# Bias table first, key buffers zeroed on GpSimd, and three row groups projected inside the attention loop

**Profiler page.** The page is one execution under the profiler, slowest core; times in us unless marked ns, Lnnn a source line. Parts: engine busy times, 40 slices in busy tenths (PEclk is TensorE's granted clock), DMA queues, the critical chain, the costliest instruction groups (busy, mean ns, idle before and its releaser), DMA issues.

```text
span 207.8 us, 6414 instructions
## 1 busy us (share of the span) xinstructions
PE 179.5 (86%) x2560; PEld 137.0 (66%) x2560; DVE 153.2 (74%) x408; ACT 113.3 (55%) x222; POOL 61.4 (30%) x121
## 2 busy tenths in 40 slices
PE   3692799989998999998999998999998835899981
PEld 2370376767776777776777765686783525799981
DVE  6479955999489788779677736987987741588666
ACT  3285378684743476437444579786701541888500
POOL 7456356020001200020002002518866674003300
PEclk9999589999999999999999999999999995999996
DMA  5995897249934768789800001100000022100007
GB/s 155 278 252 132 224 349 268 47 154 372 363 104 120 252 114 242 222 274 338 265 3 3 0 3 50 54 3 2 0 0 3 0 46 39 21 3 0 0 3 204
DMA packets 30437, 25.77 MB, mean 124 GB/s; under 512 B 8884, under 2 KB 24519, under 8 KB 30408
## 3 DMA queue, kind: packets, MB, share of 16 engines
q1 hardware_dynamic: 26744, 23.52, 37.9%
q10 hardware_dynamic: 3408, 1.33, 2.6%
q0 software_dynamic: 256, 0.52, 1.5%
HBM read 17.76 MB, written 2.36 MB: 97 GB/s over the span
## 4 chain that ended last, share of the span: by engine, by line
PE 52%; DVE 27%; ACT 8%; issue 7%; DMA 2%; SPq 1%; DVEq 1%; POOL 0%; ACTq 0%; POOLq 0%
PE pair L1236 6%; PE pair L1250 5%; PE pair L1277 5%; PE pair L1367 4%; PE pair L1324 4%; DVE mx L892 4%; PE pair L1534 3%; DVE early L791 3%; PE pair L1265 3%; PE pair L1518 3%; PE pair L1547 3%; PE pair L1456 3%; DMA b_rows<-in_L_xattn_bv_dram 2%; PE pair L1193 2%; DVE PR L895 2%
## 5 line engine op out<-in xcount | busy, mean ns | idle before, releaser
L409 POOL TENSOR_TENSOR rstd<-vare,half_neg 128x4 f32<-128x4 f32 x8 | 10.0, 1249 | 91.2 <-DVE vare L850 60.7
L668 ACT ACTIVATE PR<-PR 128x1024 f32<-128x1024 f32 x16 | 16.9, 1055 | 17.6 <-DVE PR L895 17.6
L1236 PE MATMUL pair<-BD,OH 128*128 128x64 bf16 x768 | 25.0, 193 | 0.5 <-issue 0.5
L677 ACT ACTIVATE PT<-pair 128x512 f32<-128x512 f32 x32 | 17.6, 595 | 13.8 <-PE pair L1265 13.7
L1236 PEld LDWEIGHTS pair<-BD,OH 128*128 128x128 bf16 x768 | 24.5, 98 | 0.7 <-issue 0.6
L892 DVE TENSOR_REDUCE mx<-pair 128x16 f32<-128x1024 f32 x16 | 19.4, 1211 | 3.0 <-PE pair L1250 2.9
L1250 PE MATMUL pair<-KD,QT 64*64 64x256 f32 x256 | 21.2, 402 | 0.2
L1277 PEld LDWEIGHTS pair<-VD,PT 128*64 128x64 f32 x512 | 16.2, 138 | 5.9 <-issue 5.9
L895 DVE TENSOR_TENSOR PR<-pair,mx 128x1024 f32<-128x1024 f32 x16 | 19.6, 1224 | 0.5
L1265 PE MATMUL pair<-ident,PR 128*128 128x128 f32 x128 | 17.3, 276 | 2.4 <-ACT PR L668 1.8
L1277 PE MATMUL pair<-VD,PT 128*64 128x18 f32 x512 | 17.8, 212 | 0.0
(11 more groups left out here) (216 smaller groups left out, 362.7 us busy)
## 6 DMA issues: line engine op xcount, KB each, us to landing
BB<-bins_dram SPq DMA_DIRECT2D x16, 512.0 KB, 6.0
KD<-x2r SPq DMA_DIRECT2D x2, 2048.0 KB, 12.7
w_ei<-in_L_ffn_exp_wi_dram SPq DMA_DIRECT2D x8, 256.0 KB, 4.3
w_eo<-in_L_ffn_exp_wo_dram SPq DMA_DIRECT2D x8, 256.0 KB, 4.5
w_ei<-in_fside_BxSx_dram SPq DMA_DIRECT2D x8, 192.0 KB, 6.4
X<-in_x_dram SPq DMA_DIRECT2D x4, 256.0 KB, 5.8
KD<-KT SPq DMA_DIRECT2D x32, 32.0 KB, 2.9
x_dram<-XN SPq DMA_DIRECT2D x4, 256.0 KB, 3.8
```

What stands on the lines that cost most here:

```text
L668: nc.scalar.activation(PR[:, t % 2], PR[:, t % 2], ACT.Exp).then_inc(exp_done, 1)
L677: nc.scalar.activation(PT[:, t % 2, 4 * half:4 * half + 4, :].rearrange("p c n -> p (c n)"), PTP[half][:, :], ACT.Copy).then_inc(pt_ev, 1)
L1236: mm(o, OH[:, t % 2, i * P:(i + 1) * P], BD[:, s], start=(i8_ == 0 and s == 0), stop=False, skip_group_check=True)
```

**Timings so far.**

| | before |
|---|---|
| median of three runs | 211.1 us (210.73 to 213.58) |
| the profiled execution, own time | 209.54 us |
| its span | 207.8 us |
| granted TensorE clock, mean | 0.96 |
| busy: TensorE / VectorE / ScalarE / GpSimd | 86% / 74% / 55% / 30% |
| DMA over the span | 25.77 MB, mean 124 GB/s |

**Task.**

```python
def _L0_xattn_ref(query, key, value, positions, Wq, bq, Wk, bk, Wv, bv, Wo, bo, dist_emb):
    Q = (query @ Wq + bq).reshape(B, L, H, hd).transpose(0, 2, 1, 3)
    K = (key @ Wk + bk)...
    V = (value @ Wv + bv)...
    scores = jnp.einsum('bhqd,bhkd->bhqk', Q, K) / SCALE
    diff = positions[:, :, None, :] - positions[:, None, :, :]
    dist = jnp.sqrt(jnp.sum(diff * diff, axis=-1))
    bins = jnp.clip((dist / MAX_DIST * DIST_BINS).astype(jnp.int32), 0, DIST_BINS)
    bias = dist_emb[bins].transpose(0, 3, 1, 2)
    attn = jax.nn.softmax(scores + bias, axis=-1)
    out = jnp.einsum('bhqk,bhkd->bhqd', attn, V)
    return out.transpose(0, 2, 1, 3).reshape(B, L, D) @ Wo + bo

x = x + _L0_xattn_ref(_layernorm(x), ctx_1024, ctx_1024, fside_BxSx3_0, ...)
x = x + _L0_ffn_ref(_layernorm(x), ...)
```

**Modification.** The bias table's two loads go from the middle of ScalarE's program to third place in its queue, and the biases' loads ahead of the positions'. VectorE builds the table BD before the bias columns, the differences and the statistics of group 0 and not after group 0's normalisation. KD's buffers 1 and 2 are zeroed by memsets on GpSimd (the first before group 0's inverse deviation, the second after the constants and group 1's inverse deviation) in place of two DMAs of 2 MB; the zero tile goes. Group 1's bins are computed between one-hots 0 and 1 ahead of the loop, and those of groups 2 and 3 at tiles 2 and 5 (before: groups 1, 2, 3 at tiles 0, 3, 6). Groups 1, 2 and 3 are normalised, transposed and projected to Q in the loop at tiles 1, 4 and 7. Several operations of the start change places on ScalarE and TensorE.

```diff
--- before.py
+++ after.py
@@ -105,7 +105,6 @@
         slot_iota = sb("slot_iota", [P, CAP], F32)
         XN2 = sb("XN2", [P, T, D], F32)
         XW = sb("XW", [P, T, XWW], BF16)
-        x2r = sb("x2r", [P, TG, D], F32)
         exp_iota = sb("exp_iota", [P, E], F32)
         half_neg = sb("half_neg", [P, TG], F32)
         shifts = sb("shifts", [P, 3], F32)
@@ -218,9 +217,9 @@
         slot_row = SPS[2][:, 512 - CAP:512]
         LG2 = [[OPS, MPS]] * (NG - 1)
         LGB = [PTP[0], PTP[1], SPS[0], SPS[1]]
-        KB, QB = [SPS[0], SPS[1], SPS[0], SPS[1]], [SPS[2], MPS, PTP[1], PTP[1]]
-        CTP, XTP = (0, 1, 0, 0), (1, 1, 0, 0)
-        LATE = {2: 2, 5: 3}
+        KB, QB = [SPS[0], SPS[1], SPS[0], SPS[1]], [SPS[2], PTP[1], PTP[1], PTP[1]]
+        CTP, XTP = (0, 1, 0, 0), (1, 0, 0, 0)
+        LATE = {1: 1, 4: 2, 7: 3}
 
 
         d_posq, oh_done, posq_tr, posq_done, bias_tr, perm_done, s_first, s_mm, pool_c, d_out, pool_seen = map(sem, (
@@ -255,8 +254,8 @@
             "w3_done", "f_done", "gb_mm", "gb_ready", "rsum_done", "stats_done", "rstd_done"))
         var2_done, shift_done, pool_const, dve_const, d_late = map(sem, (
             "var2_done", "shift_done", "pool_const", "dve_const", "d_late"))
-        WARM, IDENT, PART, KEYS, VD_ONES, NOUGHT, CONSTS, EBO_ZERO, LABELS = range(1, 10)
-        VD_ZERO, BIASES, WQ_SCALED, BD_READY = 1, 2, 3, 3 + JB
+        WARM, IDENT, PART, KEYS, VD_ONES, KEYS1, CONSTS, KEYS2, EBO_ZERO, LABELS = range(1, 11)
+        VD_ZERO, BD_READY, BIASES, WQ_SCALED = 1, 1 + JB, 2 + JB, 3 + JB
         sq_done, root_done, bins_done, rounded = map(sem, ("sq_done", "root_done", "bins_done", "rounded"))
         df_done, d2_done = ([sem(f"{name}_{who}") for who in ("dve", "pool")] for name in ("df_done", "d2_done"))
         by_maker = lambda sems, g: (sems[0], 1) if g == 0 else (sems[1], g)
@@ -265,7 +264,6 @@
         d_x = [sem(f"d_x{g}") for g in range(NG)]
         d_bb = [sem(f"d_bb{i}") for i in range(4)]
         d_kd = [sem(f"d_kd{g}") for g in range(NG)]
-        d_zero = [sem(f"d_zero{a}") for a in range(1, KBUF)]
 
         def chain(eng, s, first=0):
 
@@ -290,8 +288,6 @@
 
         quarter = lambda a, half, jj: a[:, 2 * TG * half:2 * TG * (half + 1), :].rearrange("p (q j) d -> p q j d", q=2)[:, :, 2 * jj:2 * jj + 2, :]
 
-        nought = x2r[:, :, :].rearrange("p t d -> p (t d)")
-
         def store_bins(eng, g):
 
             eng.wait_ge(bins_done, g + 1)
@@ -325,18 +321,11 @@
                 sp.dma_start(BB[:, t % 4, :], bins_dram[t].rearrange("j i b m -> j (i b m)").unsqueeze(0).broadcast_to([NB, JB, IB * P])
                              ).then_inc(d_bb[t % 4], 16)
 
-            def zero_keys(a):
-
-                sp.wait_ge(pool_const, NOUGHT)
-                sp.dma_start(KD[:, a], nought.unsqueeze(1).broadcast_to([P, JH, GTOK])).then_inc(d_zero[a - 1], 16)
-
             def spread_keys(g, js=range(JH)):
 
                 sp.wait_ge(k_ev, g + 1)
-                if g == 0:
-                    sp.wait_ge(pool_const, KEYS)
-                elif g < KBUF:
-                    sp.wait_ge(d_zero[g - 1], 16)
+                if g < KBUF:
+                    sp.wait_ge(pool_const, (KEYS, KEYS1, KEYS2)[g])
                 else:
                     sp.wait_ge(s_mm, TG * (g - KBUF + 1))
                 for j in js:
@@ -348,9 +337,9 @@
                 sp.dma_start(w_eo[:, e, :, :], e_wo[e].rearrange("(c p) h -> p c h", p=P)).then_inc(d_ew, 16)
 
             sp.dma_start(posT[:, :], pos.rearrange("b l c -> (b l c)").rearrange("(t n) -> t n", t=T)).then_inc(d_posq, 16)
-            load_pos(0)
             for i, v in enumerate((bq, bk, bv)):
                 sp.dma_start(brow[:, i, :], row(v)).then_inc(d_small, 16)
+            load_pos(0)
             load_x(0)
             load_cx(2)
             load_x(1)
@@ -360,20 +349,19 @@
             load_x(3)
             load_pos(2)
             load_pos(3)
-            spread_keys(0)
+            spread_keys(0, range(5))
             store_bins(sp, 0)
+            spread_keys(0, range(5, JH))
             for t in range(4):
                 spread_bins(t)
-            zero_keys(1)
             sp.dma_start(w_att[:, 3, :], Wo).then_inc(d_late, 16)
             sp.dma_start(bo_b[:, :], row(bo).broadcast_to([P, D])).then_inc(d_late, 16)
+            store_bins(sp, 1)
             spread_keys(1)
             for t in range(4, T):
                 spread_bins(t)
                 if t in (7, 11):
                     store_bins(sp, 2 + t // 11)
-                if t == 5:
-                    zero_keys(2)
                 if t in (7, 9):
                     spread_keys(2 + t // 9)
                 if t >= T - E:
@@ -438,8 +426,8 @@
             link(nc.gpsimd.memset(VD[0:L, :, :, 2 * HD:2 * HD + 1], 1.0))
             nc.gpsimd.memset(VD[L:P, :, :, 2 * HD + 1:VW], 1.0).then_inc(pool_const, 1)
             pool.wait_ge(pool_const, VD_ONES)
-            nc.gpsimd.memset(nought, 0.0).then_inc(pool_const, 1)
-            pool.wait_ge(pool_const, NOUGHT)
+            nc.gpsimd.memset(KD[:, 1].rearrange("p j n -> p (j n)"), 0.0).then_inc(pool_const, 1)
+            pool.wait_ge(pool_const, KEYS1)
             pool.wait_ge(stats_ready, 1)
             inverse_std(0)
             pool.wait_ge(posq_done, 1)
@@ -448,8 +436,6 @@
             distances(1)
             differences(3)
             distances(2)
-            pool.wait_ge(stats_ready, 2)
-            inverse_std(1)
             distances(3)
             nc.gpsimd.memset(neg_alpha[:, :], -SELU_ALPHA)
             link(nc.gpsimd.memset(ones_row[:, :], 0.0))
@@ -463,14 +449,17 @@
             nc.gpsimd.iota(slot_iota[:, :], [[1, CAP]], base=-int(FAR), channel_multiplier=0, allow_small_or_imprecise_dtypes=True)
             nc.gpsimd.iota(exp_iota[:, :], [[1, E]], base=0, channel_multiplier=0, allow_small_or_imprecise_dtypes=True)
             nc.gpsimd.tensor_copy(ident_bf[:, :], ident[:, :]).then_inc(pool_const, 1)
+            pool.wait_ge(pool_const, CONSTS)
+            pool.wait_ge(stats_ready, 2)
+            inverse_std(1)
+            nc.gpsimd.memset(KD[:, 2].rearrange("p j n -> p (j n)"), 0.0).then_inc(pool_const, 1)
+            pool.wait_ge(pool_const, KEYS2)
             for g in range(2, NG):
                 pool.wait_ge(stats_ready, g + 1)
                 inverse_std(g)
             for g in range(NG):
                 pool.wait_ge(var2_done, g + 1)
                 inverse_std(g)
-            for d in d_zero:
-                pool.wait_ge(d, 16)
             pool.wait_ge(mv2_done, T)
             nc.gpsimd.memset(ebo_rows[:, :, :].rearrange("p e h -> p (e h)"), 0.0).then_inc(pool_const, 1)
             pool.wait_ge(pool_const, EBO_ZERO)
@@ -549,6 +538,8 @@
 
             act.dma_start(CX[:, tiles(0), :], cx_dram[:, tiles(0), :]).then_inc(d_cx[0], 16)
             act.dma_start(w_att[:, 1, :], Wk).then_inc(d_wk, 16)
+            act.dma_start(tab[:, :], emb[0:NB, :].unsqueeze(1).broadcast_to([NB, JB, H])).then_inc(d_tab, 16)
+            act.dma_start(tab_last[:, :], emb[NB:NB + 1, :].broadcast_to([P, H])).then_inc(d_tab, 16)
             act.dma_start(CX[:, tiles(1), :], cx_dram[:, tiles(1), :]).then_inc(d_cx[1], 16)
             act.dma_start(w_att[:, 0, :], Wq).then_inc(d_wq, 16)
             act.dma_start(w_att[:, 2, :], Wv).then_inc(d_wv, 16)
@@ -608,38 +599,35 @@
             act.wait_ge(d_wk, 16)
             nc.scalar.activation(by_turns(w_k[:, :]), by_head(w_att[:, 1, :]), ACT.Copy).then_inc(perm_done, 1)
             evac_ct(0)
-            act.dma_start(tab[:, :], emb[0:NB, :].unsqueeze(1).broadcast_to([NB, JB, H])).then_inc(d_tab, 16)
-            act.dma_start(tab_last[:, :], emb[NB:NB + 1, :].broadcast_to([P, H])).then_inc(d_tab, 16)
             act.wait_ge(d_small, 48)
             for i in range(2):
                 last = nc.scalar.activation(by_turns(brow[:, 3 + i, :]), by_head(brow[:, i, :]), ACT.Copy)
             last.then_inc(perm_done, 1)
             evac_ct(1)
-            square(0)
             act.wait_ge(dve_const, BIASES)
             evac_k(0)
+            square(0)
             act.wait_ge(pool_const, IDENT)
             root(0)
             act.wait_ge(pool_const, VD_ONES)
             values(0)
             evac_ct(2)
-            square(1)
             evac_k(1)
             values(1)
+            square(1)
             evac_k(2)
+            evac_ct(3)
             evac_xt(0)
-            evac_ct(3)
+            values(2)
             square(2)
+            evac_k(3)
             evac_q(0)
-            values(2)
             root(1)
-            evac_k(3)
+            values(3)
             square(3)
-            values(3)
             root(2)
             root(3)
             nc.scalar.activation(junk[:, :], lnalpha[:, :], ACT.Exp)
-            evac_xt(1)
 
             def aot(t):
 
@@ -666,8 +654,6 @@
             for t in range(T):
                 act.wait_ge(sub_done, t + 1)
```

(57 more changed lines are left out.)

**Effect.** Run time went up by 2.7%.

The changed kernel took 217.05 us, the median of ten runs (216.34 to 218.91), beside 211.99 us for the kernel before in the same ten rounds. The ratio is 1.027, 95% interval 1.022 to 1.032: slower, by 5 to 6 us. Forecast were 208.8 us and a range that ends at 211.0.

The account below looks back on a forecast made before the run. TensorE was taken as the bound between 30.3 and 49.2 us, busy 17.74 of 18.90. Of 4.8 us at best (3.6 + 1.2) about 2.5 are lost, a gain of 2.3 us: 208.8 us, range 206.6 to 211.0.

Parts of the forecast that it names:

- do the same work: Loop: projections at tiles 4 and 7 in place of 2 and 5 do the same work; no cost given.
- A third projection in the loop: Tile 1: group 1's transposes and Q, 1.7 us, move there from the gap before the loop.
- waiting for Q's eviction: Tile 1: the probabilities' transposes wait up to 0.9 us for Q's eviction, as they did at tile 2.
- The first bias matmul: Start: it begins at 26.7 us in place of 30.33, 3.6 us earlier.
- the end of group 0's normalisation: Start: it stays near 22 us, since GpSimd's distances still run beside it.
- its way to the slower side: Start: second 3.51 us memset may hold VectorE's table, slipping group 0's bins 3 us or more; kernel left at 212 us.
- what TensorE has left behind the normalisation: Start: only group 0's transposes, K3, Q0 and V3 remain for TensorE, about 4.5 us.
- The two zeroing DMAs: They ran beside other work and waited on nothing that ends last.
- The stand of 1.5 us: Before tile 1: group 1's bins delay one-hot 1 to near 30.9 us, so TensorE stands about 1.5 us.
- the root: ScalarE's root, for which group 1's bins wait, comes at 27.5 us in place of 29.01.

**Why the prediction was wrong.**

**The main cause of the loss, as far as it is shown, is a wait that the new place of group 3's projection made in the loop.** The forecast held that tiles 4 and 7 in place of 2 and 5 "do the same work", and gave their move no cost. They do the same work, but beside other work. Group 3's statistics moved to tile 6, the tile in which VectorE also waits for the second norm's inverse deviation of group 0, and GpSimd makes that one behind the first norm's of group 3. VectorE stood 2.10 us, TensorE 2.24 us, and its granted clock, 1.5 us after it had resumed, fell to about 0.6 on average over 4.4 us. From tile 8 to tile 10 the changed kernel took 16.30 us and the one before 10.58.

Two facts carry this. With nothing changed but the order of GpSimd's inverse deviations, the wait and the low clock were gone, that stretch fell from 16.30 to 12.61 us and the ratio from 1.027 to 1.016; it was 1.011, clear of 1.027, in a kernel that also cut the memsets. And when the projections alone were moved, on the kernel before, the same wait of 2.10 us appeared and tile 8 to tile 10 took 15.99 us; its ratio was 1.029. In the profiles the wait and the clock are 3.69 us of the 4.99 that the changed kernel loses from tile 4 to tile 15, in the ratios some 2.4 to 3.4 us of the 5 to 6.

It isn't the only cause, and the costs don't add up. With the projections at their old tiles, without that wait, the ratio was still 1.022, since the start of the loop lost 3.4 us. With the zeroing by DMA back as well it was 1.018, so what was left of the change, the early table, the early bins and the order of the start, was a loss too. The kernel with the projections alone moved had a stand of its own of 2.54 us at the start of the loop, which the change doesn't have, so that its 1.029 can't be set against the 1.027 as a share.

The Trainium skill, page "TensorE: Matmul & The Clock Gate", section "The HAM clock gate (the "warmup" mystery)", says that the throttled state is the default and that activity releases it, with the two levels 1.2 and 2.4 GHz. The traces agree: 0.59 and 0.64 within 6 us behind the idle stretch, each a mean over a window, 1.00 again after it, and 1.00 from tile 8 to tile 10 in the kernel without the wait.

**A third projection in the loop was seen, and its size about right.** The forecast gave it 1.7 us of work, and a tile that holds one takes 1.6 us longer (6.88 for 5.27). It gave up to 0.9 us of waiting for Q's eviction, for which the row that it cites shows 0.21. From tile 0 to tile 4 the changed kernel took 21.50 us and the one before 19.03, 2.47 more, though part of this is the second memset, which the forecast had left out: it made four normalisations 3.00 us long instead of 1.11, and TensorE stood 1.46 us behind them. With the projections put back to their old tiles, tile 4 to tile 15 took 62.69 us, as before (62.76).

**The start gained nothing; the forecast had 3.6 us.** The first bias matmul was to be at 26.7 us and was at 30.61. Two terms of that sum failed, and they make up the 3.9 us.

The first is the end of group 0's normalisation, put near 22 us and measured at 24.31. A memset of a key buffer on GpSimd ran for 3.52 us beside the table and held one cast of VectorE for 3.33 us; the bins' end and the normalisation's start slipped by 2.2 us. The forecast named this as its way to the slower side and gave it too little weight. The Trainium skill, page "SBUF — State Buffer", section "Who interferes with whom", says that copies, casts and tensor_scalars of VectorE and any operation of GpSimd can want one shared port pair, that the later one stands for the whole instruction, and that an operation with two SBUF inputs stands only against a GpSimd operation that reads. The trace agrees on both: the cast ends 0.03 us after the memset, and a tensor_tensor of two SBUF inputs during the same memset takes its usual 0.17 us. With the memsets cut into eight it did not agree at one place: there one tensor_scalar stood 2.70 us, through several memsets of 0.53.

The second is what TensorE has left behind the normalisation, put at 4.5 us and measured at 6.24. It had stood 3.60 us, and its granted clock was 0.50 from 24.3 to 28.9 us. The same four steps took 4.03 us in the kernel with the zeroing back on DMA, where TensorE hardly stood before them.

How long the normalisation takes differs between kernels that share this part of the code. It took 1.10 or 1.11 us in the three traces in which it fell between two of GpSimd's distance operations, and 4.79 to 4.89 us in the three in which it ran beside them, the kernel before and the changed one among these. Where it was long, the first bias matmul came at 30.3 to 30.9 us; in the other five, at 26.3 to 28.9. The changed kernel and the one with the other order of inverse deviations share the whole program of the start, and their first bias matmuls came at 30.61 and 28.70 us. So 2 us in the start of one trace are not a difference between kernels.

**With the new start and a shorter normalisation the bins end the start, and the forecast had no term for them.** That was so in all four such traces. The one-hot of tile 0 needs the bins, which go to DRAM and come back. With the memset cut into pieces the normalisation was done at 19.13 us, one-hot 0 waited 8.32 us for that DMA and began at 27.46. With the zeroing back on DMA it waited 7.05 us and began at 26.27. In these two kernels TensorE stood 5.81 and 3.18 us before its first bias matmuls, and they took 2.72 and 2.18 us for 1.57: part of an early start was given back to the clock.

**"The two zeroing DMAs ... waited on nothing that ends last" was true of the kernel before only.** With the zeroing put back to DMA and nothing else changed, the first bias matmul came 3.4 us earlier than in the changed kernel. Two things made it so: group 0's bins ended 1.4 us earlier, with no memset ahead of them, and group 0's normalisation took 1.11 us and not 4.80, which is not the zeroing's doing as far as the traces show. One-hot 4 then waited 4.51 us for bins that stood in the queue behind keys that stood behind the zeroing. The ratio stayed at 1.030. In neither of the two kernels with the new start and that DMA was anything of it left at tile 4: moving the zeroing to GpSimd had a reason that the forecast missed, and a price that it saw.

**The early bins** did what was expected (done at 32.38 and not at 38.69 us) where group 1's projection had left the start. The stand of 1.5 us that the forecast gave them didn't come: the root was late, at 29.52 and not 27.5 us, but so were the first scores, and tile 1's bias matmuls followed them without a wait. With group 1's normalisation ahead of the loop as well, one-hot 1 came at 35.23, not 29.61 us.

What stays open: the price of the memsets alone. Taking them away puts another cost in their place, and cutting them cured only the first. Nor was a place for them tried where VectorE is idle. The new order of the loads was never put back by itself. GpSimd's second distance operation waits for positions from DRAM; it began at 17.19 us before the change and at 18.8 to 20.6 in the kernels with the new start, and no run shows what that costs.

**What to carry to other kernels.**

When a piece of work is moved to another iteration of a loop, list what each engine does in that iteration, with the helper engines' queues in their program order: one that served two consumers in separate iterations can make the second wait behind the first, here 2.10 us of a stand that grew to 3.69 with the clock. Before a start is made earlier, ask which chain ends right behind the one that is shortened (here the bins' way through DRAM, and the keys behind a zeroing DMA), since no more than the way to that one can be won. A clear of 3.5 us on GpSimd was not free here while VectorE copied or scaled: look in the trace for operations that are long only beside GpSimd's. And where one operation takes 1.1 us in some traces and 4.8 in others, a forecast that takes either for granted is a guess.

**What the runs showed of the hardware.**

- A cast of 128x16 took 3.33 us beside a GpSimd memset of 3.52 us in the changed kernel, 2.75 us in the one with the other order of inverse deviations, and ended within 0.03 us of the memset's end both times. With GpSimd idle it took 0.17 us. A one-hot of 0.74 us took 3.29 beside such a memset.
- Four tensor_scalars of 128x128 took 1.10 or 1.11 us between two GpSimd tensor_tensors, and 4.79 to 4.89 us beside them.
- Cutting the memset into eight let VectorE in between at one place (casts of 0.37 and 0.25 us) and not at the other: one tensor_scalar stood for 2.70 us through memsets of 0.53 us each. The runs don't show what decides it.
- A stand of TensorE of 2.2 us was followed by a granted clock of about 0.6 over some 4 us, in the changed kernel and in the one with the projections alone moved (its bias matmuls of that tile took 2.42 and 2.29 us); with the inverse deviations in the other order there was neither the stand nor the lower clock (1.56 us). Stands of 1.46 us (the changed kernel), 1.61 (the zeroing by DMA) and 1.95 (the memsets cut) were followed by bias matmuls of the usual 1.56 us.
- Behind a stand of 3.60 us in the start of the changed kernel the granted clock was 0.50 for 4.6 us, and the projections of K, Q and V took 1.92, 1.91 and 1.85 us. With the zeroing by DMA they took 1.19, 1.02 and 1.15.
